# Normalising each head's own rows and transposing them on VectorE, in place of a head mask and merging matmuls

## What was changed

The columns of q, k and v are permuted when their weights are split, so that column (r, g) or (g, h, r) replaces (h, g, r) order, and q and k get a permuted copy of their biases. Each head's 32 partitions are then normalised alone, over their own 8 columns of each group and block, into oc; when the 4 pairs of a unit are done, one VectorE transpose in 32x32 blocks turns oc (128 x 256) into the transposed attention output at. ScalarE and VectorE split that into at_hi and at_lo from SBUF. The head mask, o_hi, o_lo and the merging matmuls are gone, and WO is issued at step j == 2 of a unit instead of j == 3.

```diff
+        def regrouped(c):
+            w = w_proj_sb[:, c * D:(c + 1) * D]
+            if c < 2:
+                return w.rearrange("p (h g r) -> p h r g", h=HG, g=NG)
+            return w.rearrange("p (h g r) -> p g h r", h=HG, g=NG) if c == 2 else w
...
-                    src = parts[b, i, term].rearrange("(g r) t -> r g t", g=NG)
+                    src = parts[b, i, term].rearrange("(r g) t -> r g t", g=NG)
...
-                if 0 <= s - LAG_H < SPU * NU:
-                    o_low(s - LAG_H)
...
+            def merged_high(u):
+                act.wait_ge(at_done, u + 1)
+                if u >= 1:
+                    act.wait_ge(spare_filled, count("WO", u - 1))
+                act.activation(at_hi[:], at[:], ACT.Identity, bias=bias[:, 2:3]).then_inc(at_hi_done, 1)
...
+            for h in range(HG):
+                lanes = slice(HG * HD * h, HG * HD * (h + 1))
+                src = w_proj[lanes, 4 * D + E:4 * D + E + 2].rearrange("(g r) c -> r g c", g=NG)
+                act.dma_start(qk_bias[lanes, :], src).then_inc(qk_bias_in, 16)
             act.wait_ge(wp_in, 16)
-            act.activation(wp_hi[:].rearrange("p a b -> p (a b)"), w_proj_sb[:, 0:4 * D], ACT.Copy).then_inc(wp_split_hi, 1)
+            for c in range(4):
+                act.activation(projection(wp_hi, c), regrouped(c), ACT.Copy).then_inc(wp_split_hi, 1)
+            act.wait_ge(qk_bias_in, 16 * HG)
...
-                if 0 <= s - LAG_H < SPU * NU:
-                    o_high(s - LAG_H)
+                if s >= LAG_O + SPU and s % SPU == LAG_O % SPU and s <= LAG_O + SPU * NU:
+                    merged_high((s - LAG_O) // SPU - 1)
...
-            ve.wait_ge(wp_split_hi, 1)
-            ve.tensor_tensor(wp_lo[:].rearrange("p a b -> p (a b)"), w_proj_sb[:, 0:4 * D],
-                             wp_hi[:].rearrange("p a b -> p (a b)"), ALU.subtract).then_inc(wp_split, 1)
+            for c in range(4):
+                ve.wait_ge(wp_split_hi, c + 1)
+                ve.tensor_tensor(projection(wp_lo, c), regrouped(c), projection(wp_hi, c), ALU.subtract).then_inc(wp_split, 1)
+            ve.wait_ge(qk_bias_in, 16 * HG)
...
-            def mask_heads(n):
-                ve.wait_ge(chain, steps[0])
-                steps[0] += 1
-                ve.tensor_tensor(rmask[:], rden[:].unsqueeze(3).to_broadcast([P, NG, 2, HG]),
-                                 small[:, SM_HEAD:SM_HEAD + HG].unsqueeze(1).unsqueeze(1).to_broadcast([P, NG, 2, HG]),
-                                 ALU.mult).then_inc(chain, 1)
-            def normalise(n):
-                ve.wait_ge(chain, steps[0])
-                o = o_bank[n % 2][:, 0:NG * OC].rearrange("p (g c) -> p g c", g=NG)
-                if n >= 2:
-                    ve.wait_ge(o_lo_done, n - 1)
-                ve.tensor_tensor(o32[:, n % 2, :].rearrange("p (g a c) -> p g a c", g=NG, a=8),
-                                 o[:, :, 0:64].rearrange("p g (a c) -> p g a c", a=8),
-                                 rmask[:].rearrange("p g s h -> p g (s h)").unsqueeze(3).to_broadcast([P, NG, 8, HD]),
-                                 ALU.mult).then_inc(o32_done, 1)
+            def normalise(n):
+                ve.wait_ge(chain, steps[0])
+                u, j = divmod(n, SPU)
+                first, second = PAIRS[j]
+                for h in range(HG):
+                    lanes = slice(QB * h, QB * h + QB)
+                    num = weighted(n)[lanes, :, 0:64].rearrange("p g (s c) -> p s g c", s=2)[:, :, :, HD * h:HD * h + HD]
+                    ins = ve.tensor_tensor(oc[lanes, u % 2, first:second + 1:second - first], num,
+                                           rden[lanes, n % 2].unsqueeze(3).to_broadcast([QB, 2, NG, HD]), ALU.mult)
+                ins.then_inc(oc_done, 1)
+            def merge_heads(u):
+                ve.wait_ge(oc_done, SPU * (u + 1))
+                if u >= 1:
+                    ve.wait_ge(at_hi_done, u)
+                ve.transpose(at[:], oc[:, u % 2].rearrange("p b g c -> p (b g c)")).then_inc(at_done, 1)
+            def merged_low(u):
+                ve.wait_ge(at_hi_done, u + 1)
...
+                ve.scalar_tensor_tensor(out=at_lo[:], in0=at[:], scalar=bias[:, 2:3], in1=at_hi[:],
+                                        op0=ALU.add, op1=ALU.subtract).then_inc(at_lo_done, 1)
...
-                    if what == "AT":
-                        pe.wait_ge(o_lo_done, 4 * i + 4)
-                        for k, pair in enumerate(PAIRS):
-                            for half_, blk in enumerate(pair):
-                                o = m[:, blk * QB:(blk + 1) * QB]
-                                pe.matmul(o, o_hi[:, k, half_, :], merge, start=True, stop=False)
-                                mm = pe.matmul(o, o_lo[:, k, half_, :], merge, start=False, stop=True)
                     if what == "WO":
-                        pe.wait_ge(spare_free, count("AT", i))
+                        pe.wait_ge(at_lo_done, i + 1)
...
-    if 0 <= u - 2 < NU and j == 2:
-        uses.append(("AT", u - 2))
...
-    if 0 <= u - 2 < NU and j == SPU - 1:
+    if 0 <= u - 2 < NU and j == 2:
         uses.append(("WO", u - 2))
```

More of the change, by code:

```diff
@@ L52 @@
 SPU = 4
-LAG_K, LAG_P, LAG_O, LAG_H = 4, 5, 6, 7
+LAG_K, LAG_P, LAG_O = 4, 5, 6
 STEPS = SPU * (NU + 3)
@@ L61 @@
 SPLIT_VE = 12
-SM_HEAD, SM_ROW, SM_REV, SM_TOK, SM_DUMP, SM_FLAT, SM = 0, 4, 8, 16, 32, 64, 96
+SM_ROW, SM_REV, SM_TOK, SM_DUMP, SM_FLAT, SM = 0, 4, 12, 28, 60, 92
 LAG = 3
@@ L83, in constants @@
     onehot = p[None, :] % QB == np.arange(QB)[:, None]
-    half = np.zeros((P, 4 * P + QB + (S // QB) * KW), np.uint16)
+    half = np.zeros((P, 3 * P + (S // QB) * KW), np.uint16)
     half[:, 0:P] = bf16(np.eye(P))
@@ L87, in constants @@
     half[0:QB, 2 * P:3 * P] = half[64:96, 2 * P:3 * P] = bf16(onehot)
-    half[:, 3 * P:3 * P + QB] = onehot.T.astype(np.float16).view(np.uint16)
-    half[0:QB, 3 * P + QB:3 * P + QB + (S // QB) * KW] = bf16(mask.reshape(QB, -1))
+    half[0:QB, 3 * P:3 * P + (S // QB) * KW] = bf16(mask.reshape(QB, -1))
     c["c_half"] = half
@@ L103, in constants @@
     f[:, 0:P] = np.eye(P)
-    f[:, P + SM_HEAD:P + SM_HEAD + HG] = p[:, None] // QB == np.arange(HG)
     f[:, P + SM_ROW:P + SM_ROW + HG] = (p[:, None] % 32) // HD == np.arange(HG)
@@ L168, in layer_kernel @@
         w_proj_sb = sb("w_proj_sb", [P, 4 * D + E + 3], F32, actx)
+        qk_bias = sb("qk_bias", [P, 2], F32, actx)
         wg, bias = w_proj_sb[:, 4 * D:4 * D + E], w_proj_sb[:, 4 * D + E:4 * D + E + 3]
@@ L177, in layer_kernel @@
         p_lo = sb("p_lo", [P, 2, 512], FP16, actx)
[L178 to L182, removed]
+        oc = sb("oc", [P, 2, UB, NG, HD], F32, actx)
+        at = sb("at", [P, UT], F32, actx)
+        rden = sb("rden", [P, 2, 2, NG], F32, actx)
         nmax = sb("nmax", [P, 2, UB * NG], F32, actx)
@@ L189, in layer_kernel @@
         x2T = sb("x2T", [P, S], F32, actx)
-        half = sb("half", [P, 4 * P + QB + (S // QB) * KW], BF16, actx)
+        half = sb("half", [P, 3 * P + (S // QB) * KW], BF16, actx)
         identb, tri, onehot = half[:, 0:P], half[:, P:2 * P], half[0:QB, 2 * P:3 * P]
-        merge = half[:, 3 * P:3 * P + QB].bitcast(FP16)
-        mask = half[0:QB, 3 * P + QB:3 * P + QB + (S // QB) * KW].rearrange("j (b k) -> j b k", k=KW)
+        mask = half[0:QB, 3 * P:3 * P + (S // QB) * KW].rearrange("j (b k) -> j b k", k=KW)
         aux = sb("aux", [96, 2, 4, NG, P], BF16, actx)
@@ L247, in count, with projection @@
             return spare[use] + 1
+        def regrouped(c):
[3 more added lines that the diff above has]
+            return w.rearrange("p (h g r) -> p g h r", h=HG, g=NG) if c == 2 else w
+        def projection(t, c):
+            w = t[:, c, :]
+            if c < 2:
+                return w.rearrange("p (h r g) -> p h r g", h=HG, g=NG)
+            return w.rearrange("p (g h r) -> p g h r", h=HG, g=NG) if c == 2 else w
         x_in = [sem(f"x_in{b}") for b in range(B)]
@@ L253, in layer_kernel @@
         zeroed, dram_set = sem("zeroed"), sem("dram_set")
-        wp_split_hi, wp_split = sem("wp_split_hi"), sem("wp_split")
+        wp_split_hi, wp_split, qk_bias_in = sem("wp_split_hi"), sem("wp_split"), sem("qk_bias_in")
         spare_filled, spare_free = sem("spare_filled"), sem("spare_free")
@@ L265, in layer_kernel @@
         p_lo_done = [sem("p_lo_even_done"), sem("p_lo_odd_done")]
-        o_filled, o32_done, o_hi_done, o_lo_done = map(sem, ("o_filled", "o32_done", "o_hi_done", "o_lo_done"))
-        at_hi_done = sem("at_hi_done")
+        o_filled, oc_done, at_done = map(sem, ("o_filled", "oc_done", "at_done"))
+        at_hi_done, at_lo_done = sem("at_hi_done"), sem("at_lo_done")
         bo_added = sem("bo_added")
@@ L441, in w_split_third @@
                                  ALU.subtract).then_inc(w_split_gp, 1)
[L443 to L449, removed]
             steps = [1]
@@ L561, in _ @@
         def _(act):
[L562 to L568, removed]
```

(36 more changed lines are left out.)

## What the kernel has to compute

```python
q = (x @ Wq + bq).reshape(B, S, nh, hd)          # k, v likewise
scores = einsum('bqhd,bkhd->bhqk', q, k) / sqrt(hd)
attn = softmax(where(|query - key| <= 16, scores, -inf))
out = einsum('bhqk,bkhd->bqhd', attn, v).reshape(B, S, Hs)
x = layernorm(x + out @ Wo + bo)
...
x = layernorm(x + mixture_of_experts(x))          # top 2 of 8, capacity 320
```

## The kernel as it stood

| | value |
|---|---|
| median of 3 runs | 290.64 us |
| the profiled execution: span | 289.0 us |
| busy: TensorE / VectorE / ScalarE / GpSimd | 177.8 / 200.4 / 137.4 / 173.9 us |
| chain that ended last: VectorE / issue / GpSimd / TensorE | 32% / 23% / 20% / 14% |
| GpSimd o_lo, 32 of 128x256 | 23.1 us, mean 721 ns |
| ScalarE o_hi, 32 of 128x256 | 13.3 us, mean 416 ns |

### Profiler output for the unedited kernel

The page is one execution under the profiler, slowest core; times in us unless marked ns, Lnnn a source line. Parts: engine busy times, 40 slices in busy tenths (PEclk is TensorE's granted clock), DMA queues, the critical chain, the costliest instruction groups (busy, mean ns, idle before and its releaser), DMA issues.

```text
span 289.0 us, 5352 instructions
## 1 busy us (share of the span) xinstructions
PE 177.8 (62%) x1808; PEld 141.0 (49%) x1808; DVE 200.4 (69%) x574; ACT 137.4 (48%) x290; POOL 173.9 (60%) x235
## 2 busy tenths in 40 slices
PE   1358969698896978689474042002499999991000
PEld 0034746475664856458364042002389999981000
DVE  1237497979999799997975564852957677781282
ACT  3136479658465754747442110940145666650034
POOL 7153377475596945969468776889901444347282
PEclk9999568859577565857555555555759999997555
DMA  6487789584013840000001000104000222001744
GB/s 181 153 202 210 229 246 335 172 228 137 2 57 113 241 140 2 10 11 31 9 21 37 20 29 28 37 28 98 5 0 3 71 54 57 27 23 41 200 111 130
DMA packets 31242, 26.96 MB, mean 93 GB/s; under 512 B 2544, under 2 KB 27888, under 8 KB 31088
## 3 DMA queue, kind: packets, MB, share of 16 engines
q1 hardware_dynamic: 27312, 22.13, 26.5%
q0 software_dynamic: 1792, 3.44, 3.7%
q10 hardware_dynamic: 2112, 1.05, 1.2%
HBM read 16.89 MB, written 11.06 MB: 97 GB/s over the span
## 4 chain that ended last, share of the span: by engine, by line
DVE 32%; issue 23%; POOL 20%; PE 14%; DMA 6%; ACT 3%; SPq 1%; POOLq 0%; ACTq 0%; DVEq 0%
POOL returned L548 8%; POOL dispatched L498 5%; DVE nmax L823 4%; DVE ret L889 3%; DVE vx_lo L726 3%; DVE nmax L828 2%; DVE o L756 2%; PE s_bank L964 2%; PE s_bank L958 2%; PE t_bank L984 2%; POOL rstd L521 2%; DMA y<-returned 2%; DMA half<-c_half 2%; PE t_bank L979 1%; DVE qk_lo L719 1%
## 5 line engine op out<-in xcount | busy, mean ns | idle before, releaser
L548 POOL DMA_INDIRECT returned<-ye,ret x24 | 22.6, 941 | 34.9 <-DVE ye L898 29.7
L616 ACT ACTIVATE p<-t_bank 128x512 f32<-128x512 f32 x32 | 19.0, 593 | 27.6 <-PE t_bank L984 27.4
L310 POOL TENSOR_TENSOR p_lo<-p,p_hi 128x512 f16<-128x512 f32 x21 | 24.3, 1161 | 12.3 <-ACT p_hi L617 11.7
L446 POOL TENSOR_TENSOR o_lo<-o,o_hi 128x256 f16<-128x256 f32 x32 | 23.1, 721 | 13.9 <-ACT o_hi L567 13.8
L663 ACT ACTIVATE gate<-s_bank 128x320 f32<-128x320 f32 x32 | 14.0, 437 | 24.0 <-PE t_bank L1126 24.0
L823 DVE TENSOR_REDUCE nmax<-s_bank 128x8 f32<-128x512 f32 x32 | 21.6, 678 | 4.9 <-PE s_bank L964 4.9
L567 ACT ACTIVATE o_hi<-o 128x256 f16<-128x256 f32 x32 | 13.3, 416 | 24.6 <-DVE o L756 20.2
L908 DVE TENSOR_TENSOR h<-gate,t_bank 128x320 f32<-128x320 f32 x32 | 15.4, 483 | 13.4 <-ACT gate L663 13.4
L463 POOL TENSOR_SCALAR qx<-q,f32c 96x512 f16<-96x512 f16 x24 | 16.6, 699 | 10.2 <-DMA q<-qk_parts 10.0
L1001 PE MATMUL o_bank<-vx_hi,p_hi 128*128 128x66 f16 x128 | 21.4, 232 | 1.7 <-DVE p_lo L310 1.5
L958 PE MATMUL s_bank<-half 32*128 32x512 bf16 x32 | 15.7, 490 | 10.0 <-POOL qx L463 8.8
(11 more groups left out here) (159 smaller groups left out, 672.0 us busy)
## 6 DMA issues: line engine op xcount, KB each, us to landing
w_raw<-W SPq DMA_DIRECT2D x24, 256.0 KB, 5.5
qk_parts<-qk_hi SPq DMA_DIRECT2D x8, 256.0 KB, 2.1
returned<-zero SPq DMA_DIRECT2D x1, 2048.0 KB, 13.2
y<-returned SPq DMA_DIRECT2D x8, 256.0 KB, 4.6
q<-qk_parts SPq DMA_DIRECT2D x12, 128.0 KB, 2.7
k<-qk_parts SPq DMA_DIRECT2D x12, 128.0 KB
dispatched<-c_disp SPq DMA_DIRECT2D x1, 1300.0 KB, 7.0
xe<-dispatched SPq DMA_DIRECT2D x8, 130.0 KB, 2.3
```

The costliest lines, as they stand in the source:

```text
L310: engine.tensor_tensor(p_lo[:, n % 2, :], p32[:, n % 2, :], p_hi[:, n % 2, :], ALU.subtract).then_inc(p_lo_done[n % 2], 1)
L446: gp.tensor_tensor(o_lo[:, j].rearrange("p s (g c) -> p s g c", g=NG), o32[:, n % 2, :].rearrange("p (g s c) -> p s g c", g=NG, s=2), o_hi ...
L548: gp.indirect_dma_start(back, bass.IndirectOffsetOnAxis(ap=ret[0:n, e % 4, j:j + 1], axis=0), ye[0:n, e % 2, j, :], None).then_inc(returne ...
```

## On the chip

The kernel now needs 1.6% less time.

The changed kernel took 286.78 us (median of 4 runs, 286.11 to 287.34) against 291.31 us (4 runs) of the kernel before beside it: a ratio of 0.9841, 95% interval 0.9813 to 0.9869. It is faster by 4.5 us. The profiled spans are 284.3 and 289.0 us.

The account below looks back on a forecast made before the run. VectorE was taken to set the pace from 60 to 100 us, and latencies in GpSimd's queue after 145 us. With an even steady stage, 290.6 - 5 late + 0.7 at the start gave about 286 us, range 280 to 292.

Parts of the forecast that it names:

- The late gain: Last two units: no o_lo subtractions or merging-round waits, and output projection one step earlier; 5 us of some 8 gained.
- The steady stage comes out even: Middle of the attention: VectorE's added work, +2 and 3.4 us, is offset by 2 us of stalls and 3 us of waits.
- the four small multiplies: VectorE, 32 pairs: four 64-element operations replace head mask and one normalisation; 0 to +6 us, taken as +2.
- The transposes: VectorE: eight block transposes, priced as other 256-element work at 0.42 us each, add 3.4 us.
- Stalls give back 2 us: VectorE: fewer stalls should return 2 us, as GpSimd drops 23 us of work beside it.
- The sign that it went by: VectorE: a 32-element mask at twice the reciprocal's time was read as having been waiting.
- Each unit gives back 0.41 us of waiting for at_hi: Middle units: losing the round through the merging matmuls saves this wait, 3 us in all.
- The earlier projection, counted only at the end: Last two units: the output projection comes one step earlier, counted within the 5 us gained late.
- The start pays 0.7 us: Start of the kernel: splitting weights in four pieces costs about 0.7 us.
- The way to the other side: Small operations do not overlap, transposes cost double, late gain fails altogether: some 297 us; slower by over 0.5% had 0.20.

Follow-up runs that it names:

- run 588: Not a run label: 588 is x2a's mean in ns, in the changed kernel plus unused GpSimd subtractions for the first 27 pairs; measured 291.23 us.

## Looking back

### Why the prediction was right

The main cause of the measured gain: five o_lo subtractions left GpSimd's queue between the last scatters. From the first scatter of tiles 6 to 9 to the first of tiles 12 and 13 that queue has in both kernels the same twelve scatters of about 1.27 us and the work on their indices; the kernel before took 27.9 us for it, the changed one 23.5. The five subtractions took 3.8 us there, and GpSimd waited 0.76 us for its input before the last of them. With those five alone moved from GpSimd to VectorE, and the rest of the kernel as before, the stretch took 23.8 us and the kernel 286.95 us, as the whole change at 286.78 within the scatter of single executions. Five subtractions that nothing waits for, put back into the changed kernel, made the stretch 27.0 us, longer by their own length of 3.5 us, and the kernel 291.53 us. So 3.5 of the 4.4 us are shown to be time in the queue; that the rest is the wait of 0.76 us fits, but no run isolates it.

- **The late gain, forecast at 5 us:** 4.4 us in that stretch. Right in place and about in size. But it was put down to three things at once: the subtractions, the waits of the round through the merging matmuls (4.86 us of TensorE, 2.90 us of VectorE), and the earlier output projection. The projection does not count in this stretch: put back to its old step, it left the stretch at 23.7 us. The two waits went as soon as the subtractions were moved, with the merging matmuls in place, and subtractions without any such wait cost 3.5 us; so the waits came of the queue and do not measure the gain. The 5 us were taken out of their sum of some 8, and that this came near 4.4 was luck.
- **The steady stage comes out even:** right in the sum, and in part by luck, as the next two terms show. The first scores' maximum, 0.7 us late at the start, and the scatter at 153 us, 0.7 us late, leave nothing between: VectorE was busy 2.6 us more there, and its gaps were 2.6 us shorter. Up to that scatter the mask and one normalisation cost VectorE 25.0 us with their gaps, the four small multiplies 26.8: +1.8 where +2 was forecast. The transposes cost 0.445 us each, 0.42 forecast.
- **Stalls give back 2 us:** mis-sized. The sign that it went by, the mask at twice the reciprocal's time, could give nothing back, since the whole mask had been taken off already. The stalls were elsewhere: the cast of the scores' maxima and the subtraction after it fell by 6.1 us together, though nothing of them was changed; one such cast had taken 1.80 us beside two subtractions of GpSimd, and took 0.18 us without them. Against that at_lo, the low part of the attention output, now with SBUF inputs only, took 0.756 us on average in place of 0.472, 5.3 us in place of 2.8 in all; one of them took 1.23, another 0.48. Unused subtractions added on GpSimd for the first 27 pairs made this stage 4.5 us longer, nearly all of it in the normalised rows (x2a) and the same cast pair. That shows the kind and the order of the cost, not the term itself: in the kernel before x2a took 346 ns, in that run 588.
- **Each unit gives back 0.41 us of waiting for at_hi:** wrong. In the kernel before the 2.9 us of that wait were one wait, at 157 us, and none in the steady stage; the step divided a total by its count and then used the same wait again for the late gain. In its place VectorE's wait for the high part of the values, which ScalarE makes, fell from 9.1 to 6.1 us, 3 us that the forecast had not named. ScalarE had lost the split o_hi; that this is why is not shown.
- **The earlier projection, counted only at the end:** its place matters in the steady stage too. At the old step the kernel took 290.14 us and reached the scatter at 153 us 2.2 us later, as the normalised rows x2a then fell beside GpSimd's work, 834 ns on average in place of 377.
- **The start pays 0.7 us:** measured 0.72 us at the first reduction of the scores (18.81 to 19.53 us). That the four-piece split of the weights is all of it is not isolated.
- **The way to the other side, some 297 us if the late gain failed, the multiplies did not overlap and the transposes cost double:** its sum is off, since 290.6 and 6 and 7 less 5 make 298.6, or 299.3 with the start. The multiplies did not overlap (0.92 us for four). The transposes did not cost double, and the late gain held.

So the sum met the time with terms in the middle that were off in opposite directions: the stalls gave back more than was said, the wait for at_hi nothing, and the longer at_lo and the shorter wait for the values were not in it. The single losses do not add up to the gain: the projection put back, subtractions added late and subtractions added early cost 3.4, 4.75 and 4.45 us, each most of the gain of 4.5 us or all of it. That fits a steady stage in which what the change frees just pays for the work that it gives to VectorE. Open is the last 1.0 us: behind the first scatter of tiles 12 and 13 the changed kernel needs 107.7 us and the kernel before 108.7, with the same work. The other versions lie at 108.0 to 109.1, and no run isolates it; the profiled execution of the changed kernel was the fastest of its four, 0.67 us under their median, so part of it may be scatter.

### What to carry to other kernels

Look for the stretch in which one in-order queue sets the pace, and count what stands in it that need not: here five subtractions of 0.7 to 1.1 us were worth as much as the whole rewrite, and moving them was enough (286.95 us beside 286.78). To part a queue from the waits behind it, put work back that nothing waits for. Before a total of waiting is spread over all units, look whether it was one wait. And an operation that comes off one engine may pay on another, in instructions that were not touched; compare their mean lengths before and after.

### What the runs showed of the hardware

A short VectorE operation can stand for over 1 us while GpSimd works: two x2a (128 x 128 each) took 0.61 us in one place and 2.26 us in another, and a cast of 128 x 32 took 0.18 and 1.80 us; the slow ones ended as a subtraction of GpSimd ended. The price of a small undisturbed VectorE operation went by elements per partition, not by partitions: 32 x 64 elements took 219 ns and 128 x 64 in another operation 216, while 128 x 256 took 419 and 128 x 8 still 166. So four pieces of 32 x 64, a fourth of the elements of 128 x 256, took 0.92 us, about twice its time. A block transpose of 128 x 256 fp32 elements in SBUF took 445 ns, hardly more than an elementwise operation of that size.
